# Three blocks made one: expert weights prepared in pairs inside the steps of an embedding

### What does this kernel compute?

```python
h = tok_table[x] + segm_table[seg] + pos                  # 4 x 1024 x 192
xa = _layernorm(h)
x_norm = rmsnorm(xa, ln_w)
latent = silu(x_norm @ w_comp)                             # 192 -> 128
params = (latent @ w_reso).reshape(B, L, 12, 4)            # 128 -> 48
gate = clip(sigmoid(sig(p0)*sig(p2)*cos(pi*(sig(p1)-sig(p3)))*temp)*1.2-0.1, .05, .95)
...                                                        # attention, dense feed-forward
h1 = gelu(xf @ fc1_w[e] + fc1_b[e])                        # every expert e, routed tokens
y  = (layernorm(h1)*ln_w[e] + ln_b[e]) @ fc2_w[e] + fc2_b[e]
```

### What does the change do?

The three functions become one, `prepare`, with one block. The pipeline of the embedding is fully unrolled to 11 steps; step n also takes two experts, spread over the steps n to n+2. Raw weights land in the W1 and W2 slots of the experts two places later (the last two experts in a spare area and a part of `latT`), so the loads of the first 14 experts wait for nothing. GpSimd makes the lower half of W1, which VectorE made, and the diagonals of ln_b with one instruction per expert in place of three. ScalarE scales W1 in place first, then casts it. The segment flags are all turned once ahead of the steps, and the gathers start as soon as the token indices are there. The parameters of a group are multiplied one step later than the latent.

```diff
-                setup(nc, sbuf, sems, bank, locals())
-                embed(nc, sbuf, sems, prime, bank, locals())
-                write_gates(nc, sbuf, sems, locals())
+                prepare(nc, sbuf, sems, prime, bank, locals())
...
+    NS = NB * NSEG
+    PER = 2
+    STEPS = NG + 3
+    n1, n2 = 2 * FH, FK * D
...
+        late = sbuf(ctx, "late", [P, n1 + 2 * n2])
...
-        RING = 4
-        n1, n2 = RING * 2 * FH, RING * FK * D
-        stage = v.hbuf[:].rearrange("p t d -> p (t d)")
-        raw1 = stage[0:HD + 1, 0:n1].rearrange("p (r c n) -> p r c n", r=RING, c=2)
-        raw2 = stage[:, n1:n1 + n2].rearrange("p (r c n) -> p r c n", r=RING, c=FK)
-        w2c = v.x1buf[:, 0:RING * FK, :].rearrange("p (m k) d -> p m k d", m=RING)
...
+        def raw1(e, c):
+
+            parts = HD + 1 - c
+            if e == E - 2:
+                return lat_stage(c, 6, parts, FH)
+            if e == E - 1:
+                return late[0:parts, c * FH:(c + 1) * FH]
+            return v.W1[0:parts, e + PER, c].rearrange("d a n -> d (a n)").bitcast(F32)
+
+        def raw2(e):
+
+            if e >= E - 2:
+                k = e - (E - 2)
+                a = late[:, n1 + k * n2:n1 + (k + 1) * n2]
+            else:
+                a = v.W2[:, e + PER].rearrange("p a k d -> p (a k d)").bitcast(F32)
+            return a.rearrange("p (k d) -> p k d", k=FK)
...
+        def pipeline(step):
+            for n in range(STEPS):
+                def tile(behind):
+                    i = n - behind
+                    return (i, i % 2, i // 2) if 0 <= i < NG else None
+                step(tile, n)
+
+        def pair(q):
+            return range(PER * q, PER * q + PER) if 0 <= q < E // PER else ()
...
+            for e in range(E - 2):
+                load(e, ld_pair[e // PER])
+                if e == 1:
+                    sp.dma_start(v.wreso[:], v.w_reso).then_inc(s.ld_reso, 16)
+                    sp.dma_start(wpr, halves(v.w_proj)).then_inc(s.ld_wl, 16)
+                    sp.dma_start(wqkv[:, 0:3 * D], v.w_qkv).then_inc(s.ld_wl, 16)
+                    sp.dma_start(wqkv[:, 3 * D:], v.w_outgate).then_inc(s.ld_wl, 16)
+            sp.wait_ge(s.early_ok, 1)
+            sp.wait_ge(s.rope_ok, 4)
+            for e in (E - 2, E - 1):
+                load(e, (s.ld_e14, s.ld_e15)[e - (E - 2)])
...
+            def diagonals(q):
+
+                for e in pair(q):
+                    if e >= 2 * PER:
+                        pool.wait_ge(s.raw2_read, e - 2 * PER + 1)
+                    pool.tensor_tensor(diag[:, e % (2 * PER)], eye[:, e:e + 1, :].broadcast_to([P, FK, E]),
+                                       lnb[:, e, :].rearrange("p (k o) -> p k o", o=1).broadcast_to([P, FK, E]),
+                                       ALU.mult).then_inc(s.diag_ok, 1)
+
+            def first_lo(q):
+
+                for e in pair(q):
+                    pool.wait_ge(s.w1_hi, e + 1)
+                    for c in range(2):
+                        r = slice(0, HD + 1 - c)
+                        ins = pool.tensor_tensor(v.W1[r, e, 1, c, :], raw1(e, c), v.W1[r, e, 0, c, :], ALU.subtract)
+                    ins.then_inc(s.w1_lo, 1)
...
+            diagonals(0)
+            diagonals(1)
+            pool.wait_ge(s.ld_small, 7 * 16)
...
             for c in range(NG):
                 norm(c)
                 if c + 2 < NG:
                     pool.wait_ge(s.h_ok, done(c, 2, 1))
                     gather(c + 2, c % 2)
-
-
-        def pipeline(eng, step):
-            run_steps(eng, step, NG, 2, width=2)
+                diagonals(c + 2)
+                first_lo(c)
...
+            def first_scaled(q):
+
+                for e in pair(q):
+                    wait_raw(act, e)
+                    for c in range(2):
+                        ins = act.activation(raw1(e, c), raw1(e, c), ACT.Copy, scale=WS)
+                    ins.then_inc(s.w1_in, 1)
+
+            def first_hi(q):
+
+                for e in pair(q):
+                    act.wait_ge(s.w1_in, e + 1)
+                    if e >= PER:
+                        act.wait_ge(s.w1_lo, e - PER + 1)
+                    for c in range(2):
+                        r = slice(0, HD + 1 - c)
+                        ins = act.activation(v.W1[r, e, 0, c, :], raw1(e, c), ACT.Copy)
+                    ins.then_inc(s.w1_hi, 1)
+
+            def second_scaled(q):
+
+                for e in pair(q):
+                    wait_raw(act, e)
+                    act.wait_ge(s.raw2_read, e + 1)
+                    act.wait_ge(s.cols_ok, 1)
+                    w = raw2(e)
+                    for k in range(FK):
+                        ins = act.activation(w[:, k, :], w[:, k, :], ACT.Copy, scale=lnw[:, e, k:k + 1])
+                    ins.then_inc(s.w2_scaled, 1)
+
+            def second_hi(q):
+
+                for e in pair(q):
+                    act.wait_ge(s.centred, e + 1)
+                    if e >= PER:
+                        act.wait_ge(s.w2_lo, e - PER + 1)
+                    act.activation(v.W2[:, e, 0], raw2(e), ACT.Copy, scale=WS).then_inc(s.w2_hi, 1)
...
+            def step(tile, n):
...
+                first_scaled(n)
+                second_scaled(n)
+                first_hi(n)
+                if tile(2):
+                    i = tile(2)[0]
+                    act.wait_ge(s.lat_mm, done(i))
+                    act.wait_ge(s.lat_kept, prev(i))
+                    act.wait_ge(s.par_mm, prev(i))
+                    act.activation(latS[:], bank[4][:], ACT.Silu).then_inc(s.lat_ok, 1)
+                    wait_alone(act, s.lat_ok, done(i))
+                    if i == 2:
+                        act.wait_ge(s.wl_ok, 1)
+                    if i == 6:
+                        act.wait_ge(s.w1_lo, E - 1)
+                    act.activation(v.latT[:, 0, i * (G * P):(i + 1) * (G * P)], latS[:], ACT.Copy).then_inc(s.lat_hi, 1)
+                second_hi(n - 1)
...
+            for c in range(NG):
+                mm = pe.transpose(bank[6 + c // 4][0:NS, (c % 4) * P:(c % 4 + 1) * P],
+                                  v.seg_hot[:, c].rearrange("p b k -> p (b k)"), v.ident)
+            mm.then_inc(s.seg_turned, 1)
...
+                if n == 0:
+                    bias_sums(0)
+                bias_sums(n + 1)
+                if tile(2):
+                    i = tile(2)[0]
+                    pe.wait_ge(s.xT_a, done(i))
+                    pe.wait_ge(s.xT_v, done(i))
+                    pe.wait_ge(s.lat_ok, prev(i))
+                    for k in range(2):
+                        mm = pe.matmul(bank[4][:], v.wcomp[:, k, :], xT[:, k, :], start=(k == 0), stop=(k == 1))
+                    mm.then_inc(s.lat_mm, 1)
+                column_sums(n)
...
+            def centre(q):
+
+                for e in pair(q):
+                    dve.wait_ge(s.col_sum, e + 1)
+                    total = bank[6][:, (e % PER) * D:(e % PER + 1) * D].rearrange(
+                        "p (o n) -> p o n", o=1).broadcast_to([P, FK, D])
+                    dve.scalar_tensor_tensor(raw2(e), total, -1.0 / FH, raw2(e),
+                                             ALU.mult, ALU.add).then_inc(s.centred, 1)
+
+            def second_lo(q):
+
+                for e in pair(q):
+                    dve.wait_ge(s.w2_hi, e + 1)
+                    dve.scalar_tensor_tensor(v.W2[:, e, 1], raw2(e), WS, v.W2[:, e, 0],
+                                             ALU.mult, ALU.subtract).then_inc(s.w2_lo, 1)
...
+                second_lo(n - 2)
+                centre(n - 1)
+                if n == 1:
+                    fold_attention()
+                if tile(3):
+                    i = tile(3)[0]
+                    dve.wait_ge(s.par_mm, done(i))
+                    dve.tensor_copy(v.params[:, i * G:(i + 1) * G, :],
+                                    bank[5][:, 0:G * 4 * H].rearrange("p (b n) -> p b n", b=G)).then_inc(s.par_ok, 1)
...
+            pipeline(step)
+            dve.wait_ge(s.ld_b2, 16)
+            dve.wait_ge(s.raw2_read, E)
+            dve.tensor_tensor(v.B2[:], bank[7][0:E, 0:D], v.B2[:], ALU.add).then_inc(s.b2_ok, 1)
+
```

More of the change, by code:

```diff
@@ L215, in halves, with prepare, carve @@
     return w.rearrange("(k d) n -> d k n", k=2)
-def setup(nc, sbuf, sems, bank, v):
+def prepare(nc, sbuf, sems, prime, bank, v):
     v = named("Shared", v)
+    NS = NB * NSEG
+    PER = 2
+    STEPS = NG + 3
+    n1, n2 = 2 * FH, FK * D
     with ExitStack() as ctx:
+        late = sbuf(ctx, "late", [P, n1 + 2 * n2])
+        early = [0]
+        def carve(parts, *shape):
+            n = int(np.prod(shape))
+            a = late[0:parts, early[0]:early[0] + n]
+            early[0] += n
+            if len(shape) == 1:
+                return a
+            names = "abc"[:len(shape)]
+            return a.rearrange(f"p ({' '.join(names)}) -> p {' '.join(names)}", **dict(zip(names, shape)))
+        id_rows = carve(NT, 2, P)
+        idf = carve(NT, 2, P)
+        idg = carve(NT, P)
```

(179 more changed lines are left out.)

360 lines of the change are left out of this document (103 added, 257 removed).

### What did one profiled run look like?

The page is one execution under the profiler, slowest core; times in us unless marked ns, Lnnn a source line. Parts: engine busy times, 40 slices in busy tenths (PEclk is TensorE's granted clock), DMA queues, the critical chain, the costliest instruction groups (busy, mean ns, idle before and its releaser), DMA issues. The chain is left out here.

```text
span 1163.9 us, 29612 instructions
## 1 busy us (share of the span) xinstructions
PE 912.6 (78%) x7955; PEld 649.3 (56%) x7956; DVE 807.7 (69%) x2409; ACT 588.8 (51%) x1309; POOL 709.0 (61%) x952
## 2 busy tenths in 40 slices
PE   3847882888888888858878851289999999999972
PEld 2524441777667776625545531167677677777752
DVE  5955533788888888636777761377887777777983
ACT  4924322344444444356455420167666666667873
POOL 4557523576666666421677867446666666667695
PEclk9965555899999999959999985599999999999997
DMA  6822200000000000010112212212222222223583
GB/s 169 230 34 42 34 0 1 1 2 0 0 0 0 0 0 0 1 42 15 57 58 82 74 61 93 70 47 77 71 69 79 72 72 79 72 70 95 161 242 93
DMA packets 70777, 68.74 MB, mean 59 GB/s; under 512 B 11690, under 2 KB 66006, under 8 KB 70710
## 3 DMA queue, kind: packets, MB, share of 16 engines
q1 hardware_dynamic: 58294, 42.67, 13.9%
q0 software_dynamic: 12256, 25.22, 7.1%
q10 hardware_dynamic: 160, 0.06, 0.0%
HBM read 39.53 MB, written 28.34 MB: 58 GB/s over the span
## 5 line engine op out<-in xcount | busy, mean ns | idle before, releaser
L1834 PE MATMUL bank<-W,exT 97*128 (+3 forms) x852 | 165.0, 328 | 0.3
L1847 PE MATMUL bank<-W,hT 128*128 (+1 forms) x1278 | 145.0, 248 | 13.7 <-issue 6.8
L1847 PEld LDWEIGHTS bank<-W,hT 128*128 128x128 f16 x1278 | 106.3, 97 | 59.1 <-issue 25.1
L811 POOL TENSOR_TENSOR rn<-ms,neghalf 128x24 f32<-128x24 f32 x32 | 133.5, 4173 | 3.5 <-POOL ms L808 1.4
L1757 POOL DMA_INDIRECT y_tok<-y,dest_i x110 | 117.0, 1063 | 21.7 <-issue 21.7
L2098 DVE BATCH_NORM_STATS2 est<-h 128x6 f32<-128x384 f32 x142 | 79.1, 557 | 66.4 <-ACT h L1897 64.2
L1206 POOL DMA_INDIRECT x_rows<-xp,slot_i x96 | 104.2, 1086 | 28.3 <-issue 28.3
L1897 ACT ACTIVATE h<-bank 128x384 f32<-128x384 f32 x142 | 69.6, 490 | 89.0 <-PE bank L1834 83.8
L1834 PEld LDWEIGHTS bank<-W,exT 97*128 97x128 f16 (+1 forms) x852 | 79.7, 98 | 40.0 <-issue 3.3
L1322 PE MATMUL bank<-xnT,w 96*128 96x512 f16 x384 | 95.9, 411 | 2.2 <-ACT xnT L1295 2.2
L1753 POOL TENSOR_TENSOR ers<-eva,neghalf 128x1 f32<-128x1 f32 x142 | 81.3, 572 | 11.9 <-POOL eva L1745 0.2
(11 more groups left out here) (312 smaller groups left out, 2121.9 us busy)
## 6 DMA issues: line engine op xcount, KB each, us to landing
xin<-x_rows SPq DMA_DIRECT2D x110, 98.0 KB, 2.0
hbuf<-in_L_ffn_fc_w SPq DMA_DIRECT2D x32, 288.0 KB
x1buf<-y_tok SPq DMA_DIRECT2D x32, 288.0 KB, 3.9
x_rows<-xp SPq DMA_DIRECT2D x8, 384.0 KB, 2.9
xin<-x_rows SPq DMA_DIRECT2D x32, 96.0 KB, 2.3
out<-hbuf SPq DMA_DIRECT2D x32, 96.0 KB, 2.8
y_tok<-y,dest_i POOLq DMA_INDIRECT x110
x_rows<-xp,slot_i POOLq DMA_INDIRECT x96
```

The lines of the kernel that those rows point to most:

```text
L811: pool.tensor_tensor(rn[:], ms[:], v.neghalf[:, 0:NQ], ALU.pow).then_inc(s.a_rn, 1)
L1834: mm = pe.matmul(HP[m][:, 0:FH], xT[0:rows, m, 2 * a + c, :], w[0:rows, b, c, :], start=(j == 0 and c == 0), stop=(j == 2 and c == 1))
L1847: mm = pe.matmul(YP[m][:, 0:D], hT[:, m, a, c * P:(c + 1) * P], w[:, b, c, :], start=(j == 0 and c == 0), stop=(j == 2 and c == FK - 1))
```

### What were the times without the change?

| | |
|---|---|
| time, median of 3 | 1166.13 us |
| time of the profiled execution | 1165.58 us |
| its span | 1163.9 us |
| busy: TensorE / VectorE / ScalarE / GpSimd | 912.6 / 807.7 / 588.8 / 709.0 us |
| granted TensorE clock, mean over the span | 0.886 of full speed |

### What happened to the run time?

The edit saved 2.7% of the run time.

The changed kernel takes 1135.51 us (median of 4 runs, 1130.64 to 1139.22) beside 1166.89 us before: ratio 0.9733, 95% interval 0.9691 to 0.9775, so 31.4 us less. Of the profiled executions, after's is 31.20 us shorter (1165.58 to 1134.38 us), and its gates end 31.54 us earlier, at 155.26 us instead of 186.80. The gain lies wholly in the stretch that was changed.

A forecast was written before the change was run, and what follows sets the result against it. GpSimd was taken as the new bound, near 14 us per step, taken as 15. Start 27, seven steps to 132, then 9, 16 and 8 put the gates at about 165 instead of 187: 1144 us, range 1122 to 1168.

The forecast's parts named there:

- The direction and the removed border: Between expert preparation and embedding: removing the border fills idle times; chance 0.82 of faster by over 0.3%, gates 22 us earlier.
- One reading behind the forecast: Embedding before, at half clock: a step is bound by the chain through all the engines, not by one of them.
- the filled idle times: Embedding before: VectorE busy 11.5, ScalarE 6.9, GpSimd 13.5 us in 20; the change was to fill the rest.
- The sum: End of the gates: 27 us start, seven steps of 15 to 132, then 9, 16 and 8: about 165 us.
- The start: First group's statistics, estimated at 27 us: gathers start early but share the DMA queues with the weights.
- The turn: One embedding step with its experts: near 14 us of GpSimd work, taken as 15 for waits between engines.
- the last group's end: Last group's two steps behind GpSimd's last turn, ahead of the gates: 16 us.
- that last turn and the gates: End of the stretch: GpSimd's last turn without gathers adds 9 us, the gates 8 us.
- The step on GpSimd as the new bound: Each step: gathers 5 us, roots and small operations about 4, lower halves and diagonals 4.7; near 14 us on GpSimd.
- The way it could have been slower: TensorE at half clock: about 10 us per step becomes 20, finish near 205, kernel about 1184 us; chance of slower 0.12.

### Why was the prediction right, and where its sum was not?

Below, a turn is the time from one group's variance on GpSimd to the next group's; the times of marks are from the start of the traced executions.

**The main cause.** The kernel got 31.4 us faster (1166.89 to 1135.51) because the embedding starts 43 us earlier, at the price of turns that are 15 us longer in all. Two things let it start earlier: the experts are prepared inside its steps, and its gathers no longer wait for the end of the preparation. With all expert work put back ahead of the steps and everything else left as changed, the kernel took 1155.75 us: within the new form of the kernel, the overlap is worth 20.2 us. In the trace that run's gates end 21.7 us later than the changed kernel's: its first group's statistics come 55 us later, and its turns, without experts, are 4.0 us shorter each.

**What the overlap had to pay for.** The preparation's new form, put ahead, is slower than the old one: ScalarE's part of it ends at 87.00 us in place of 63.98, for it starts 13.0 us later, behind the decay factors, and scales W1 in a pass of its own. So the overlap's 21.7 us about repay the 23.0 us that this form costs, and what is left of the gain is about as large as that of the lighter embedding, 32.9 us (next but one). Whether the old preparation ahead of the new embedding would have done as well was not run; the marks of the traces, added up, put its gates near 154 us (an estimate), beside 155.26 of the changed kernel.

**The direction and the removed border** were right as forecast: with the border between the blocks gone and work for the engines that idled in the embedding, the earlier start gains much more than the longer steps cost. The first variance moved from 79.01 to 36.24 us, the turn from 11.29 to 13.38. One reading behind the forecast was not right: it took a step of the embedding before as bound by a chain through all the engines. The row that it read has TensorE busy for 15.88 of 20 us at half clock, more than any other engine, and with the experts put ahead TensorE is busy for all 9.83 us of a turn at that clock. With experts in the turn the mean clock is 0.75; how much of the 20.2 us comes from that was not separated.

**What was left out: a lighter embedding.** The prediction gave the removed border and the filled idle times the whole gain. But with the experts ahead of the steps 11.1 us stay, and they are a balance: in that trace the preparation loses 23.0 us, while the embedding gains 10.6 from the preparation's end to the first variance, 13.4 in the turns and 8.9 behind them. Segment flags turned once, gathers at the start, unrolled steps and the parameters one step later were changed together there; that run's turn takes 9.38 us instead of 11.29 at the same half clock. Which of them gives how much was not tried.

**The sum** came to 165 us for the end of the gates, and it is 155.26. The start was said to be at 27 us and is 36.24. VectorE reached its first addition of positions only at 32.27, behind the chain of decay factors; these waited for rope tables that landed at 26 us, behind the weights. With the decay factors waiting for their own loads alone, the first variance came at 30.62; the other 3.6 us stay open. The turn was taken as 15 us and is 13.38 (11.3 us less over seven); the last group's end was taken as 16 us behind GpSimd's last turn and is 10.1; that last turn and the gates came out 0.9 us shorter each. Errors of +9, -11, -6 and -2 us leave the forecast of 1144 us 8.5 too high, within its range. That a late start was more than made up for by shorter turns is luck; with the start alone as it came, the same sum would have given about 174 us, a gain of 13.

**The step on GpSimd as the new bound** was right for the changed kernel, but not for its neighbours. In the trace GpSimd works through its turn without a wait, and doubling its lower halves of W1 lengthened the turns by 3.4 to 4.3 us and the kernel to 1167.51. But taking three of four gathers off it did not shorten the turns (13.6 to 16.0 us), and moving the lower halves to VectorE took the kernel to 1159.98. A second loop is as long: centring on VectorE, column sums, segment product and transposes on TensorE, then normalization, statistics and lower half of W2 on VectorE, 13.8 us, of which 1.7 are a hold: the first of two instructions that make the lower half of W2 starts beside GpSimd's subtractions, ends 0.6 us after them and takes 2.43 us in place of 0.75. The Trainium skill, in "SBUF — State Buffer", section "Who interferes with whom", says that VectorE and GpSimd share a pair of SBUF ports, that in VectorE's two-port modes the one that comes second is blocked for the whole instruction of the other, and that a VectorE instruction with two inputs from SBUF contends with a GpSimd instruction that reads SBUF. The traces agree that such instructions run late beside GpSimd's subtractions: an addition of 0.95 us took 4.80 with three of four gathers taken off GpSimd, and a normalization of 0.37 us took 4.02 with the decay factors on their own loads (whether it ran in a two-port mode no trace shows). They do not show a hold over the whole row as a rule: with the experts ahead, the same lower half of W2 and four subtractions took turns (last part below).

**The way it could have been slower** was TensorE's clock at one half through all steps, priced at 20 us per step in place of 15, with 1184 us for the kernel. It did not come: the mean clock of most turns is 0.75. In five of the seven turns of the changed kernel, twelve bias products behind a wait of 1.4 to 4.0 us take 4.02 us, and the twelve column sums of the same width that follow take 2.12. The slow ones cost the second loop little there: the column sums begin 0.4 to 0.5 us behind the centring. Where a wait of over 4 us fell ahead of the column sums, these took 4 us and the turn was of 16 to 18 us, as with three of four gathers taken off GpSimd and with the lower halves on VectorE. In the latter a turn takes 17.96 us at a mean clock of 0.62 and 13.76 at 1.00. So the risk was real, of about the size that was priced per step, but it did not fall on the changed kernel's loop.

### What carries over to other kernels?

Before two stages are merged because they leave each other's engines idle, price the merge against the best form of the two apart: here the work that was moved into the steps ended 23 us later in its new form where it stood alone, and running it inside gave back 22; the lighter embedding was a gain by itself. After such a merge, look for a loop that runs over two engines beside the busiest engine's own list: here shortening that engine's list alone gave nothing, and moving work from it to the loop lengthened the turns. When GpSimd is given elementwise work, see which VectorE instruction it will lie over in the turn; in these runs instructions that read PSUM and statistics kept their times beside it.

### What did the runs show of the hardware that was not expected?

- A VectorE instruction was held through a whole row of four GpSimd subtractions, not through one: with the decay factors on their own loads, a normalization of 0.37 us that started at 100.96 us took 4.02 us and ended at 104.98, with the subtractions from 101.35 to 104.86. Statistics (0.35 us, in the changed kernel) and a centring from PSUM (0.74 us, with the experts ahead) kept their times beside the same GpSimd work.
- The row is not always one hold. With the experts ahead, two instructions for the lower half of W2 met such a row in its second subtraction: they took 1.10 and 1.46 us in place of 0.75, and GpSimd's third and fourth subtraction 1.47 and 1.42 in place of 0.90, so the two engines took turns. What decides between the two was not found.

```profile
61.55 4.61 POOL L388 TENSOR_TENSOR W<-W 97x384 f16<-97x384 f32 x4 [1.46 <-ACT W L474]
...
62.90 2.48 DVE L714 SCALAR_TENSOR_TENSOR W<-W 128x576 f16<-128x576 f32 x2 [2.70 <-ACT W L494]
```

- With the decay factors on their own loads the embedding started 5.6 us earlier, the subtractions came over another VectorE instruction, and three turns were of 17.2 us in place of 13.4; runs of that one kernel lay between 1125.81 and 1145.20 us. That the spread of its runs comes from this was not traced.
- TensorE's clock fell and rose once in each of those five turns of the changed kernel. Its table for TensorE alone (busy us, granted clock, DMA share, GB/s) shows 0.50, which is 1.2 GHz, for the twelve bias products behind a wait of 1.64 us, and 1.00, which is 2.4 GHz, for what follows the latent's product; twelve matmuls 192 wide take 4.02 us there and 2.12 here.

```profile
core 0: us, PE busy (x), PEclk, DMA share, GB/s
...
100.30:104.20 3.90, 3.90 (x12) 0.50 0.16 34
...
107.00:110.00 3.00, 3.00 (x16) 1.00 0.00 0
```
